# Sixteen embedding gathers in one row, and six inverse roots moved from GpSimd to VectorE

## The diff under test

GpSimd issues all sixteen gathers one after another, with a power of one element ahead of them. For pairs 0 to 5 VectorE makes the root from an integer seed and two Heron steps with reciprocals, and ScalarE applies scale and shift. Pair 6 and the last two tiles keep GpSimd's power and VectorE's normalisation; the last two tiles go through moments, power, transposition and copy singly. Pairs are turned at every second step, the maxima of w1 at step 22 in place of 20 and spread at 24 in place of 22, and the low halves of w1 are made in other portions.

```diff
-TURN_AT = {0: 1, 2: 2, 4: 3, 6: 4, 8: 5, 11: 6, 13: 7}
-ROOTS = ((0, 1, 2), (3,), (4,), (6,), (7,))
+OWN_ROOTS = 6
+SQRT_SEED = 0x1FBD1DF5
+SQRT_C = 1 - 3.05e-4
-MAX_STEPS = (20, 32)
-SPREAD_STEPS = (22, 34)
+MAX_STEPS = (22, 32)
+SPREAD_STEPS = (24, 34)
...
             for j in range(3 * PARTS):
-                if 1 + j < PAIRS:
+                if 1 + j < PAIRS - 1:
                     sp.wait_ge(gathered[1 + j], 32)
+                if 1 + j == PAIRS - 1:
+                    sp.wait_ge(gathered_last, 16)
...
+            pool.memset(pow_probe[:], 1.0).then_inc(probe_set, 1)
+            pool.wait_ge(probe_set, 1)
+            pool.tensor_tensor(pow_probe[:], pow_probe[:], pow_probe[:], ALU.pow)
             pool.wait_ge(tok_in, 16)
...
-            for n in range(4):
-                take_pair(n)
-            pool.wait_ge(small_in, 80)
-            first_roots(0)
-            take_pair(4)
-            take_pair(5)
-            first_roots(1)
-            first_roots(2)
-            take_pair(6)
-            take_pair(7)
-            first_roots(3)
-            first_roots(4)
-            pool.wait_ge(norm_ready, TILES)
+            for n in range(PAIRS):
+                first, second = pair_tiles(n)
+                take(first, gathered[n])
+                take(second, gathered[n] if n < PAIRS - 1 else gathered_last)
+            pool.wait_ge(small_in, 80)
+            for k, ts in enumerate(LATE_ROOTS):
+                late_root(k, ts)
+            pool.wait_ge(norm_ready, 2 * OWN_ROOTS)
+            pool.wait_ge(late_norm, TILES - 2 * OWN_ROOTS)
...
+                if i == CHUNK - 1:
+                    pe.wait_ge(x_ready, PAIRS + 1)
...
-                if i in TURN_AT:
-                    turn_pair(TURN_AT[i])
+                if i % PPP == 1 and i // PPP + 1 < PAIRS - 1:
+                    turn_pair(i // PPP + 1)
+                if i in (CHUNK - 4, CHUNK - 3):
+                    turn_late(i - CHUNK + 4)
...
+            def norm_own(n):
+                act.wait_ge(shift1_ready, n + 1)
+                if n >= 2:
+                    act.wait_ge(norm_turned, n - 1)
+                for i, t in enumerate(pair_tiles(n)):
+                    act.activation(norm_rows[:, n % 2 * 2 + i, :], emb_rows[:, t, :], ACT.Identity,
+                                   bias=shift1[:, t:t + 1], scale=rstd[:, t:t + 1]).then_inc(norm_ready, 1)
...
+                if i % PPP == 0 and n < OWN_ROOTS:
+                    norm_own(n)
+                if i % PPP == 1 and n < PAIRS - 1:
+                    bring(n)
...
+            def own_root(n):
+                tiles = pair_tiles(n)
+                ts = slice(tiles[0], tiles[1] + 1)
+                dve.wait_ge(gathered[n], 32)
+                moments(tiles)
+                dve.tensor_scalar(quarter[:, ts], meanvar[:, ts, 1], EPS, 0.25, ALU.add, ALU.mult)
+                then_wait(dve.tensor_scalar(vareps[:, ts], meanvar[:, ts, 1], EPS, SQRT_C * SQRT_C / 16, ALU.add, ALU.mult))
+                then_wait(dve.tensor_scalar(root_a[:, ts].bitcast(I32), vareps[:, ts].bitcast(I32), 0.5, float(SQRT_SEED),
+                                            ALU.mult, ALU.add))
+                then_wait(dve.reciprocal(inv_a[:, ts], root_a[:, ts]))
+                for t in tiles:
+                    ins = dve.scalar_tensor_tensor(out=root_b[:, t:t + 1], in0=inv_a[:, t:t + 1], scalar=vareps[:, t:t + 1],
+                                                   in1=root_a[:, t:t + 1], op0=ALU.mult, op1=ALU.add)
+                then_wait(ins)
+                then_wait(dve.reciprocal(inv_b[:, ts], root_b[:, ts]))
+                for t in tiles:
+                    ins = dve.scalar_tensor_tensor(out=root_c[:, t:t + 1], in0=inv_b[:, t:t + 1], scalar=quarter[:, t:t + 1],
+                                                   in1=root_b[:, t:t + 1], op0=ALU.mult, op1=ALU.add)
+                then_wait(ins)
+                then_wait(dve.reciprocal(rstd[:, ts], root_c[:, ts]))
+                dve.scalar_tensor_tensor(out=shift1[:, ts], in0=meanvar[:, ts, 0], scalar=-1.0, in1=rstd[:, ts],
+                                         op0=ALU.mult, op1=ALU.mult).then_inc(shift1_ready, 1)
...
+            own_root(0)
             dve.wait_ge(wgc_done, 1)
             dve.tensor_copy(wgc[:], bank[4][:, 0:P]).then_inc(wgc_ready, 1)
+            for n in range(1, OWN_ROOTS):
+                own_root(n)
+            dve.wait_ge(gathered[OWN_ROOTS], 32)
+            late_variance(pair_tiles(OWN_ROOTS))
+            dve.wait_ge(gathered[PAIRS - 1], 16)
+            late_variance((before_last,))
+            dve.wait_ge(rstd_ready, 1)
+            dve.wait_ge(norm_turned, OWN_ROOTS - 1)
+            for i, t in enumerate(pair_tiles(OWN_ROOTS)):
+                norm_tile(t, i)
+            dve.wait_ge(gathered_last, 16)
+            late_variance((last_tile,))
+            dve.wait_ge(rstd_ready, 2)
+            dve.wait_ge(norm_turned, OWN_ROOTS)
+            norm_tile(before_last, 2)
             dve.wait_ge(rstd_ready, 3)
+            norm_tile(last_tile, 3)
...
-            w1_low(slice(0, 2 * INNER))
+            w1_low(slice(0, INNER))
             turned_greatest(1, 2)
-            w1_low(slice(2 * INNER, 3 * INNER))
+            w1_low(slice(INNER, 2 * INNER))
             powers_of_two(1, SECOND)
...
+            w1_low(slice(2 * INNER, 4 * INNER))
             dve.wait_ge(w1_high, EXPERTS // 2)
-            w1_low(slice(3 * INNER, 8 * INNER)).then_inc(w_split, 1)
+            w1_low(slice(4 * INNER, 8 * INNER)).then_inc(w_split, 1)
```

More of the change, by code:

```diff
@@ L52 @@
 PC = 2 * P
-TURN_AT = {0: 1, 2: 2, 4: 3, 6: 4, 8: 5, 11: 6, 13: 7}
-ROOTS = ((0, 1, 2), (3,), (4,), (6,), (7,))
-RSQRT_SEED = 0x5F3759DF
+OWN_ROOTS = 6
+SQRT_SEED = 0x1FBD1DF5
+SQRT_C = 1 - 3.05e-4
 SQUARE_STEP = 15
-MAX_STEPS = (20, 32)
-SPREAD_STEPS = (22, 34)
+MAX_STEPS = (22, 32)
+SPREAD_STEPS = (24, 34)
 HIGH_STEP = 36
@@ L173, in build @@
         vareps = sb("vareps", [P, TILES])
-        rstd, gain_a, gain_b = (sb(n, [P, TILES]) for n in ("rstd", "gain_a", "gain_b"))
-        half_bits = sb("half_bits", [P, TILES], I32)
+        rstd, shift1 = (sb(n, [P, TILES]) for n in ("rstd", "shift1"))
+        quarter, root_a, root_b, root_c, inv_a, inv_b = (
+            sb(n, [P, TILES]) for n in ("quarter", "root_a", "root_b", "root_c", "inv_a", "inv_b"))
+        pow_probe = sb("pow_probe", [P, 1])
         norm_rows = sb("norm_rows", [P, 4, P])
@@ L271, in build @@
         gathered = [sem(f"gathered{n}") for n in range(PAIRS)]
+        gathered_last = sem("gathered_last")
+        probe_set = sem("probe_set")
+        shift1_ready, late_norm = sem("shift1_ready"), sem("late_norm")
         dve_step = sem("dve_step")
@@ L317, in pair_tiles @@
             return (t, t + 1)
+        before_last, last_tile = pair_tiles(PAIRS - 1)
+        LATE_ROOTS = (slice(pair_tiles(OWN_ROOTS)[0], pair_tiles(OWN_ROOTS)[1] + 1),
+                      slice(before_last, before_last + 1), slice(last_tile, last_tile + 1))
         def part(j):
@@ L367, in _, with take, late_root @@
         def _(pool):
+            pool.memset(pow_probe[:], 1.0).then_inc(probe_set, 1)
+            pool.wait_ge(probe_set, 1)
+            pool.tensor_tensor(pow_probe[:], pow_probe[:], pow_probe[:], ALU.pow)
             pool.wait_ge(tok_in, 16)
[L370 to L380, removed]
+            def take(t, landed):
+                pool.indirect_dma_start(out=emb_rows[:, t, :], out_offset=None, in_=emb,
+                                        in_offset=bass.IndirectOffsetOnAxis(ap=tok_sb[:, t:t + 1], axis=0),
+                                        ).then_inc(landed, 16)
+            for n in range(PAIRS):
+                first, second = pair_tiles(n)
+                take(first, gathered[n])
+                take(second, gathered[n] if n < PAIRS - 1 else gathered_last)
+            def late_root(k, ts):
+                pool.wait_ge(var_ready, k + 1)
+                pool.tensor_tensor(rstd[:, ts], vareps[:, ts], cst[:, C_POW:C_POW + ts.stop - ts.start], ALU.pow
                                    ).then_inc(rstd_ready, 1)
-            for n in range(4):
-                take_pair(n)
             pool.wait_ge(small_in, 80)
-            first_roots(0)
-            take_pair(4)
-            take_pair(5)
-            first_roots(1)
-            first_roots(2)
-            take_pair(6)
-            take_pair(7)
-            first_roots(3)
-            first_roots(4)
-            pool.wait_ge(norm_ready, TILES)
+            for k, ts in enumerate(LATE_ROOTS):
+                late_root(k, ts)
+            pool.wait_ge(norm_ready, 2 * OWN_ROOTS)
+            pool.wait_ge(late_norm, TILES - 2 * OWN_ROOTS)
             for g in range(GROUPS):
@@ L462, in turn_pair, with turn_late @@
                 for i in range(2):
-                    pe.wait_ge(norm_ready, 2 * n + i + 1)
+                    if n < OWN_ROOTS:
+                        pe.wait_ge(norm_ready, 2 * n + i + 1)
```

(48 more changed lines are left out.)

## What the kernel has to compute

```python
h = jnp.take(W.T, x, axis=0)                 # x: (4, 512) ids, W: (128, 50257)
n = (h - mean(h)) / sqrt(var(h) + 1e-5)      # over the 128 features
xb = jnp.einsum('btd,hd->bth', n, B)
s = jnp.tanh(s @ A.T + xb_t)                 # for each of 512 positions
...
h = h + attn(n)
h = h + ffn(layernorm(h))                    # router, 8 experts, shared expert
```

## Where the time went without the edit

| what | before |
|---|---|
| time, median of 3 runs | 184.28 us (181.99 to 186.07) |
| profiled execution's own time | 181.16 us |
| its span | 179.4 us |
| PE busy | 137.1 us, 76% |
| DVE busy | 127.4 us, 71% |
| ACT busy | 104.7 us, 58% |
| POOL busy | 84.5 us, 47% |
| chain that ended last, by engine | POOL 21%, PE 18%, DMA 18%, ACT 15%, DVE 12% |

### One profiled run, no edit

One profiled execution on the slowest core, in us unless ns is written; L12 is line 12 of the kernel. 1 busy time (PEld: TensorE's weight loads), 2 busy tenths in 40 slices (PEclk: granted clock), 3 DMA queues, 4 the chain that ended last, 5 costly groups with the idle time before them and its releaser, 6 DMA issues.

```text
span 179.4 us, 3250 instructions
## 1 busy us (share of the span) xinstructions
PE 137.1 (76%) x1005; PEld 98.1 (55%) x1005; DVE 127.4 (71%) x366; ACT 104.7 (58%) x241; POOL 84.5 (47%) x77
## 2 busy tenths in 40 slices
PE   0105977787888888886799998899879889999710
PEld 0105855665566666675445887467545557666510
DVE  1245686949599975999779899488477678887730
ACT  2001434699989973587779993666454546564400
POOL 3778864900000000343100568662687787876580
PEclk9999999999999999999999999999999999999975
DMA  5664345999000000012200032410123343433331
GB/s 133 175 184 144 91 121 182 312 390 367 5 0 0 4 0 4 2 60 83 93 4 0 22 99 89 149 44 16 53 40 40 40 43 31 42 33 35 29 33 15
DMA packets 9955, 14.37 MB, mean 80 GB/s; under 512 B 1936, under 2 KB 4624, under 8 KB 9936
## 3 DMA queue, kind: packets, MB, share of 16 engines
q1 hardware_dynamic: 5904, 10.45, 17.5%
q0 software_dynamic: 4032, 3.67, 13.5%
HBM read 10.71 MB, written 3.41 MB: 79 GB/s over the span
## 4 chain that ended last, share of the span: by engine, by line
POOL 21%; PE 18%; DMA 18%; ACT 15%; DVE 12%; issue 11%; POOLq 1%; SPq 1%; DVEq 0%
POOL emb_rows L372 8%; DMA w_sb<-x_rows,row_in 6%; PE bank L656 6%; POOL w_sb L416 6%; ACT attn_out L726 5%; POOL out L423 4%; PE bank L681 4%; DMA xblk<-x_rows,row_in 4%; ACT states L703 4%; DMA w_sb<-w 3%; ACT w_hl L745 3%; ACT w_hl L743 3%; PE bank L669 2%; DMA emb_rows<-emb,tok_sb 2%; DMA out<-w_sb,row_of 2%
## 5 line engine op out<-in xcount | busy, mean ns | idle before, releaser
L423 POOL DMA_INDIRECT out<-w_sb,row_of x20 | 31.3, 1564 | 9.1 <-DVE w_sb L1207 5.1
L479 PE MATMUL bank<-states,sq_sb 128*128 128x128 f32 x112 | 27.1, 324 | 5.7 <-ACT states L703 0.3
L656 PE MATMUL bank<-w_hl,xblk_t 128*128 x120 | 29.2, 380 | 1.0 <-issue 1.0
L404 POOL TENSOR_TENSOR rstd<-vareps,cst 128x2 f32<-128x2 f32 x8 | 5.7, 710 | 45.2 <-DVE vareps L854 45.2
L479 PEld LDWEIGHTS bank<-states,sq_sb 128*128 128x128 f32 x112 | 17.4, 195 | 14.2 <-ACT states L703 13.6
L477 PE MATMUL bank<-x_in,sq_sb 128*128 128x128 f32 x112 | 23.3, 290 | 2.1 <-ACT x_in L696 2.1
L813 ACT ACTIVATE w_sb<-bank,factor 128x512 f32<-128x512 f32 x20 | 13.7, 687 | 18.4 <-PE bank L656 17.1
L416 POOL DMA_INDIRECT w_sb<-x_rows,row_in x16 | 18.0, 1126 | 10.9 <-issue 6.4
L703 ACT ACTIVATE states<-bank 128x128 f32<-128x128 f32 x56 | 15.5, 277 | 12.6 <-PE bank L479 10.1
L681 PE MATMUL bank<-w_hl,w_sb 128*128 x160 | 16.7, 246 | 5.9 <-issue 3.4
L477 PEld LDWEIGHTS bank<-x_in,sq_sb 128*128 128x128 f32 x112 | 17.8, 199 | 3.3 <-ACT x_in L696 2.2
(11 more groups left out here) (161 smaller groups left out, 292.4 us busy)
## 6 DMA issues: line engine op xcount, KB each, us to landing
w_sb<-w SPq DMA_DIRECT2D x24, 256.0 KB, 5.8
x_rows<-norm SPq DMA_DIRECT2D x4, 256.0 KB, 2.4
out<-attn_out SPq DMA_DIRECT2D x4, 256.0 KB
late<-places SPq DMA_DIRECT2D x1, 619.5 KB, 8.6
sw_sb<-sw SPq DMA_DIRECT2D x2, 256.0 KB
cst<-consts SPq DMA_DIRECT2D x1, 420.0 KB
sq_sb<-sq SPq DMA_DIRECT2D x1, 384.0 KB
out<-w_sb,row_of POOLq DMA_INDIRECT x20
```

The lines of the kernel that those rows point to most:

```text
L423: pool.indirect_dma_start(out=out, out_offset=bass.IndirectOffsetOnAxis(ap=row_of[:, k:k + 1], axis=0), in_=out_blk[k % RING], in_offset=N ...
L479: pe.matmul(pre, at, states[:, i * COLS:(i + 1) * COLS], start=False, stop=True).then_inc(pre_ready, 1)
L656: mm = pe.matmul(hb[:], xblk_t[:, k % 3, b * P:(b + 1) * P], w[:, bass.ds(e * INNER + a * EXPERTS * INNER, INNER)], start=(j == 0), stop=( ...
```

## Timing with the edit

The kernel now needs 5.1% more time.

The kernel with the change took 192.26 us (median of 10 runs, 191.26 to 194.38), the kernel before 183.34 us beside it (10 runs, 181.65 to 186.07). The ratio is 1.0509, with a 95% interval of 1.046 to 1.0558: slower, where 181.3 us was forecast. The ratios in this document compare only runs in the faster of two states of the chip, so they can differ a little from the quotient of the medians beside them.

A forecast was written before the change was run, and what follows sets the result against it. The prediction took a chain of transfers, not the recurrence, to bound the kernel. Gathers issued 3.1 us earlier gave 184.28 - 3.1 = 181.2, rounded up for VectorE's tight queue to 181.3 us, between 178.8 and 183.6.

The forecast's parts named there:

- So the transfers stay last, and the 3.1 us reach the end whole.: Whole kernel: transfers still bound it, so gathers issued 3.1 us earlier shorten 184.28 us to 181.2.
- the third square: ScalarE's square awaiting the fifth weight part, 7.0 us after the last gather's landing: start near 32.1 in place of 35.28.
- step 15 has its input near 28.7: Recurrence input from VectorE's queue: ready near 28.7 us, over a microsecond before the weights call for it.
- 23.9 and 5: VectorE's queue: five pairs end near 23.9 us; two late groups with powers, turning and copy add about 5.
- The rival named in the forecast: VectorE's short instructions take 0.35 us, a pair about 4, step 15 near 35.5, kernel about 186.5; no own chance given.

## Looking back

### Why the prediction missed

**The main cause.** The change made the kernel slower, at a ratio of 1.051 (1.046 to 1.0558), because sixteen indirect gathers without a break hold up semaphore updates of TensorE and VectorE, the signals by which an engine tells that an instruction is done. From about 15 to 25.5 us finished matmuls were announced to ScalarE 2.1, 5.9 and 3.6 us late, and VectorE's instructions waited up to 2.3 us for updates of their own engine. Step 4 of the recurrence began at 26.10 us in place of 20.32. Two pauses filled with powers that nobody reads (2.8 us from start to start in place of 1.25, after the eighth and the twelfth gather, where the kernel before has 2.8 and 2.5) removed every recorded late update and brought the ratio to 1.0075 (1.0026 to 1.0124), which is 8.0 of the 9.3 us. Pauses of 1.8 and 2.2 us cured part: 1.034 (1.0235 to 1.045, from few runs).

**What it was not.** Each suspect was taken out of the changed kernel alone, in one run each: VectorE's root chain (191.8 us), weight transfers beside the gathers (192.4), the power of one element ahead of the gathers (192.8), the norms on ScalarE (191.8). All stayed within 0.6 us of 192.26, with updates up to 5.9 to 7.6 us late. In the other direction, the kernel before with its gathers in a row and its roots left out took 187.6 us in one run, against 184.3 for one of the kernel before (whose runs spread to 188.94), with updates of TensorE up to 3.9 us late and the first square at 39.01 us in place of 33.51.

**The step that failed: "So the transfers stay last, and the 3.1 us reach the end whole."** The forecast took the earlier gathers as a pure gain: they would be issued 3.1 us earlier, the weights with them, and nothing else would move. The first half held. The last gather was issued at 21.70 us (21.7 forecast) and had landed near 24.4 (25.1 forecast), and the last weight parts went out from 24.5 on in place of 28.3. But the transfers did not stay last. ScalarE's first square waited for the recurrence until 43.95 us, while the third square had been forecast for 32.1 by its weights, which had indeed landed at 32.62, so the 3.1 us were won on a path that no longer counted. The powers between the gathers looked like dead time on GpSimd; their second effect, as breaks, was in no term of the sum.

**The second step that failed: "step 15 has its input near 28.7".** The input was complete at 42.2 us. (The forecast's own terms, 23.9 and 5, add to 28.9.) The step counted VectorE's queue, and turning and copy for the two late groups alone. That queue was well sized when undisturbed: 2.72 us a pair against an estimate of 2.7. Left out was TensorE, which turns each of the other pairs between two steps of the recurrence. In the changed kernel its matmuls had the durations of the 1.2 GHz level until about 43 us: a pair took 0.80 us in place of 0.49, and with the turning (0.46 us) and ScalarE's copy (0.40) two steps took 3.30 us, against 1.71 in the kernel before at 20 to 24 us. From step 4 to the first square that made 17.85 us in place of 13.2. It was not all a consequence of the late updates: with the long pauses and no late update the input was complete at 34.64 us and the first square came at 36.64, against 33.51 before. Turning the pairs one step earlier as well brought the input to 31.11 (though the last gather was issued 3.4 us later than in the changed kernel) and the square to 33.12, with TensorE at its faster level from about 23 us, and the ratio to 1.001 (0.9965 to 1.0056). There the weights held the squares again.

The Trainium skill's page "TensorE: Matmul & The Clock Gate", section "What's actually happening", says that the array stands at 1.2 GHz by default and that activity releases it to 2.4 GHz. The traces agree in part. In the kernel with pauses and earlier turning a granted clock of 0.50 stands beside pairs of 0.79 us, behind a stretch in which TensorE was busy 2.10 us of 4, and in the changed kernel the pairs stayed at 0.80 us through the long waits. But with the pauses alone TensorE was busy 5.05 us of every 6 from 14 to 32 us, and its pairs still took 0.80 us until about 36 us. Why it stayed slow there is not shown.

**The rival named in the forecast** was a VectorE pair of 4 us because short instructions might take 0.35 us each, with 186.5 us. Undisturbed they follow each other at about 0.20 us. Its direction came true by another way: waits of VectorE on itself did appear, but the kernel with that chain removed was as slow.

**What stays open.** By what path a gather holds up another engine's update is not shown. Nor is it known why ScalarE's updates were on time, or whether the pace of the gathers or their number in a row decides: the runs changed both together. Whether GpSimd's pause must be filled with work was not tried. The Trainium skill's page "SBUF — State Buffer", section "Who interferes with whom", has VectorE and GpSimd share a port pair that locks, and transfers contend with no compute engine. That lock alone doesn't account for these waits: with VectorE's root chain gone TensorE's updates came up to 7.6 us late, while the recorded ones of VectorE were on time. And whatever the ports do, TensorE and ScalarE stood still beside the gathers, so for this kernel the measurement decides.

### What to carry to other kernels

Work between indirect gathers can be of use as a pause: before closing the gaps, look whether engines beside a long row wait for semaphores that finished work should already have raised, and compare each end with the start that it releases. When a transfer path is shortened, recompute the path that comes second with every engine on it, at the clock level that it will have there, and not only the engine whose work the change adds. Put work that interrupts a recurrence, such as turning its next inputs, one step ahead of its need.

### What the runs showed of the hardware

- In rows of sixteen gathers at 1.25 us each, updates of TensorE came up to 7.6 us late and those of VectorE up to 3.0 us (2.3 in the kernel after), from the tenth gather or so (15 us) until the last had landed and a little longer (in the kernel after until 25.5 us, its last packet ended at 24.1). In the two kernels without VectorE's root chain only those of TensorE are recorded late. ScalarE's came within 0.05 us. In the kernel after, the releases lie mostly about 0.7 us, or a multiple of it, apart. With 2.8 us between two starts after the eighth and the twelfth gather none of those recorded was late.
- The gathers themselves don't queue up in the row: from the seventh on their packets end 2.4 to 2.7 us after the start of their issue. The last gather of the kernel before and of the one with long pauses takes 3.1 and 3.0 us.
- The clock row read 1.00 in the first 36 us and more of kernels whose matmul pairs took 0.80 us, the duration seen elsewhere with a granted clock of 0.50. There the durations tell the level and the row doesn't.
- Undisturbed, a VectorE instruction on 128 x 2 elements takes 0.16 to 0.17 us, the reciprocal too, and a chain of them that waits on its own semaphore goes at 0.20 us a piece.
